# First edge stage of a graph network: packing over 512 edges at once

## The chip, the cores and the metric

The kernel runs on one core of a Trainium2 chip. The metric is the time on the device in microseconds (us), the median of several executions. Before the change it is 5549.26 us (three runs, 5548.88 to 5553.06).

## The reference

The reference runs four graph layers over 50,000 nodes and 50,000 edges, 128 features wide, each with a layer norm and ReLU ahead and a residual around. The edges are sorted by target. Only the first layer's edge part matters here:

```python
h = jnp.maximum(_layernorm(x, axis=-1), 0.0)
msg = jnp.concatenate([h[src], edge_attr_128], axis=-1) @ W1 + b1
msg_sum = jax.ops.segment_sum(msg, dst, num_segments=N)
deg = jax.ops.segment_sum(jnp.ones(...), dst, num_segments=N)
node_msg = msg_sum / jnp.maximum(deg, 1.0)[:, None]
```

## The kernel before, in words

Nodes and edges are worked on in 98 steps of 512, and a step is 4 tiles of 128 rows (TILES). The stages follow one another with a barrier between them: a preparation (`prepare`), then an edge stage and a node stage for each layer. Each stage is a software pipeline: every engine runs the same list of steps with its own lags (`each_step`), and the engines meet at semaphores. No planner sets the order; the code of each engine is its order.

The preparation computes lists on the core: the permuted gather indices (`idx_placed`), for each edge the values of `row_tab` (one over the degree, the slot of the last edge of a run, first edge, target), and `starts`, the number of runs ahead of each step. A run is a stretch of edges with one target. The lists go to tables in HBM, from which the stages load them.

In the first edge stage (`mean_edges`) a step i goes this way. SP loads the step's gather indices (L746); POOL gathers 512 node rows in four indirect DMAs (L678, in `gather`), into one of four slots; a slot is free again when h of four steps before is made. DVE takes the moments (L253, L260), ACT the square root (L268), DVE the scale (L278, L285), ACT makes h (L292). PE turns h (e_t, L883), ACT copies it (L842), PE forms the messages from edge features and h (e_m, L865, L867), ACT adds the bias (L848). DVE runs a scan along the edges that starts anew where a run begins (L794). PE turns the sums back (e_r, L875) and DVE scales them by one over the degree (L812).

Then comes the packing. Only the last edge of each run is kept, and kept rows are moved together. For this DVE makes 0/1 matrices, the picks (L803), which compare the slot of each edge with 1, 2, ...; PE multiplies them with the rows (e_c, L893 to L897), ACT copies the result (`e_packed`, L834), and SP stores it (L739). Before the change this is done in halves of 256 edges: three products for each, and two stores of 256 rows of 130 values. A store also writes rows behind its last run, and the next store begins there. So each store has to wait until the one before has landed: SP waits on `placed` in front of every store (L738). The row of the table at which a store begins is read from `starts` into a register.

SP's queue holds, for step i in this order: the index load, store of half 0 of step i - 14, edge features of step i - 4 (L756), the mask of the scan (`keep`, L761), the row values (L766), store of half 1. One slot set of PSUM takes the products (`ps_c`), so PE waits for ACT's copy of the step before. Behind the stage, `mean_nodes` reads the packed table (L937). A fill of a 25 MB table, started by the preparation on ACT's queue (L503), still runs during the first steps.

Of the kernel before, what the change touches and what calls it, by code (L numbers as in the profile page):

```python
# [16 lines left out]
P = 128  # L17
# [338 lines left out]
def build(nc, size, a, out, scratch):  # L356
    with ExitStack() as ctx:
        k = Kept(nc, ctx, size)

        prepare(nc, size, a, scratch, out, k)  # L360
        mean_edges(nc, size, a, scratch, k)
# [12 lines left out]

def prepare(nc, size, a, scratch, out, k):

    S = size.steps
    with Phase(nc, "prep") as ph:
# [27 lines left out]
        idx_placed = ph.sb("idx_placed", [P, S * 2 * TILES], I32)  # L406
# [37 lines left out]
        row_tab = ph.sb("row_tab", [P, S, LISTS * TILES], I32)  # L444
# [111 lines left out]
        def _(dve):  # L556
# [83 lines left out]
            dve.tensor_tensor(place_last[:, :], run_slot[:, :], last[:, :], ALU.mult)  # L640
# [63 lines left out]
def mean_edges(nc, size, a, scratch, k):  # L704
# [5 lines left out]
    with Phase(nc, "e0") as ph:  # L710
        idx, idx_in = ph.loaded("idx", [P, 2 * TILES], I32)
        edge, edge_in = ph.loaded("edge", [D, ROWS])
        keep, keep_in = ph.loaded("keep", [P, ROWS], BF16)
        row, row_in = ph.loaded("row", [P, LISTS * TILES], I32)
# [5 lines left out]
        pick, pick_ready = ph.made("pick", [P, HALVES, 3 * P])  # L720
# [12 lines left out]
        @block.sync  # L733
        def _(sp):
            def place_half(j, u, begins, h):

                if not (isinstance(j, int) and j == 0 and h == 0):
                    sp.wait_ge(placed, (j * HALVES + h) * 16)  # L738
                sp.dma_start(run_rows(scratch["mean_runs"], begins[h], HALVES),  # L739
                             at(packed, j)[:, HALVES * h:HALVES * h + HALVES, :]).then_inc(placed, 16)  # L740

            def body(i, u):
                if live(i, S):
                    if begun(i - 4):
                        sp.wait_ge(at(x_in, u), moved(i - 4, u, TILES))
# [16 lines left out]
                j = i - 8  # L762
                if live(j, S):
                    if begun(j - 4):
                        sp.wait_ge(res_ready, j - 3)
# [4 lines left out]
            sp.wait_ge(placed, HALVES * 16 * S)  # L770
# [12 lines left out]
        def _(dve):  # L783
            def body(i, u):
# [12 lines left out]
                if live(j, S):  # L797
                    dve.wait_ge(at(row_in, u - 9), moved(j, u - 9))
                    if begun(j - 2):
                        dve.wait_ge(pack_done, j - 1)  # L800
                    for t in range(TILES):
                        wide = P * (1 + t % HALVES)
                        ins = dve.tensor_scalar(at(pick, u - 9)[:, t // HALVES, P * (t % HALVES):P * (t % HALVES) + wide],  # L803
                                                k.place_row[:, 0:wide],
                                                at(row, u - 9)[:, LAST_SLOT * TILES + t:LAST_SLOT * TILES + t + 1].bitcast(F32),
                                                None, ALU.is_equal)
                    ins.then_inc(pick_ready, 1)
                    dve.tensor_copy(at(res, u - 9)[:, :, D:RUN_COLS].rearrange("p t n -> p n t"),
                                    at(row, u - 9)[:, FIRST_EDGE * TILES:(DST + 1) * TILES].bitcast(F32).rearrange(
                                        "p (n t) -> p n t", t=TILES))  # L810
                    dve.wait_ge(out_done, j + 1)
                    dve.tensor_tensor(at(res, u - 9)[:, :, 0:D], at(ps_r, u - 9)[:, :, :],  # L812
                                      spread(values(at(row, u - 9), INV_DEG), D), ALU.mult).then_inc(res_ready, 1)
# [9 lines left out]
        def _(act):  # L823
            def body(i, u):
# [4 lines left out]
                if live(j, S):  # L829
                    act.wait_ge(pack_done, j + 1)  # L830
                    if begun(j - 6):
                        act.wait_ge(placed, (j - 5) * HALVES * 16)
# [25 lines left out]
        def _(pe):  # L858
            def body(i, u):
# [26 lines left out]
                if live(j, S):  # L886
# [4 lines left out]
                    for b in range(HALVES):  # L891
                        low, high = HALVES * b, HALVES * b + 1
                        pe.matmul(ps_c[b][:, 0, :], at(pick, u - 10)[:, b, 0:P], at(res, u - 10)[:, low, :], start=True,  # L893
                                  stop=False)
                        pe.matmul(ps_c[b][:, 0, :], at(pick, u - 10)[:, b, P:2 * P], at(res, u - 10)[:, high, :],
                                  start=False, stop=True)
                        ins = pe.matmul(ps_c[b][:, 1, :], at(pick, u - 10)[:, b, 2 * P:3 * P],  # L897
                                        at(res, u - 10)[:, high, :], start=True, stop=True)
# [1841 lines left out]
```

## Time and profile before

| what | value |
|---|---|
| profiled execution, its time | 5553.06 us |
| its span | 5553.0 us |
| median of three runs | 5549.26 us |
| PE, DVE, ACT, POOL busy | 69%, 70%, 35%, 55% of the span |
| first edge stage | 72.38 us to 777.87 us |

The rows are from one profiled execution. Times in them are us from the start of the span, unless marked ns. PE is TensorE, PEld its weight loads, DVE VectorE, ACT ScalarE, POOL GpSimd, SP the engine that issues most transfers; "SPq" marks an issue in its queue. Each f32 product on PE shows as two matrix instructions. The arrow "<-" after idle time names what ended it. A few per cent of the records are missing.

### The profile page before, as it was taken

The numbers are of one execution on the slowest core, as the hardware profiler recorded it, in microseconds if no ns is written. First come the engines' busy times: TensorE is split into PE (matmuls) and PEld (weight loads), VectorE is DVE, ScalarE is ACT, GpSimd is POOL, SyncE is SP. The second block draws the span as 40 slices with busy tenths as digits, with TensorE's granted clock in tenths as the row PEclk, the third lists the DMA queues.
The fourth block names the chain that finished last, engine by engine and source line by source line (L and its number), as shares of the span: only waits on it lengthen the run. The fifth ranks groups of instructions, "written<-read, shape, count | busy, mean of one in ns | idle before, by whom it ended". The sixth has DMA issues, their size and how long they took to land. (4 is left out here: it accounts for less than half of the span.)

```text
span 5553.0 us, 78447 instructions
## 1 busy us (share of the span) xinstructions
PE 3832.7 (69%) x16966; PEld 2540.9 (46%) x16966; DVE 3883.1 (70%) x12531; ACT 1958.3 (35%) x4351; POOL 3037.0 (55%) x2764
## 2 busy tenths in 40 slices
PE   2767744332799996699755578878566798888830
PEld 1545533332477775544455566667422343333310
DVE  4766658884588876756655556666498788888756
ACT  1555523332122222255555522222166333333310
POOL 3666627776776600000377768888700677777730
PEclk9998865555899999999877779898799899999965
DMA  8666657774666627966676667777599111111149
GB/s 291 141 140 145 144 143 234 219 214 149 177 184 180 182 57 228 303 206 210 213 224 213 214 141 131 130 129 132 95 346 321 37 32 37 40 42 44 45 159 366
DMA packets 912565, 921.62 MB, mean 166 GB/s; under 512 B 164711, under 2 KB 615031, under 8 KB 912111
## 3 DMA queue, kind: packets, MB, share of 16 engines
q1 hardware_dynamic: 528378, 525.51, 32.9%
q10 hardware_dynamic: 251957, 246.40, 13.1%
q0 software_dynamic: 131904, 146.31, 13.0%
q14 instruction: 237, 1.94, 0.1%
q8 instruction: 89, 1.46, 0.1%
HBM read 525.03 MB, written 426.96 MB: 171 GB/s over the span
## 5 line engine op out<-in xcount | busy, mean ns | idle before, releaser
L689 POOL DMA_INDIRECT at_first_table<-n_h,n_first_edge x784 | 803.0, 1024 | 1124.8 <-POOLq L688 937.5
L2582 PE MATMUL e_m<-e_by_rel,rel_w 128*128 128x512 f32 x1568 | 718.3, 613 | 0.0
L678 POOL DMA_INDIRECT e_xs<-x_table,e_idx x392 | 377.1, 962 | 421.1 <-POOLq L677 307.1
L678 POOL DMA_INDIRECT e_x<-x,e_idx x392 | 410.3, 1047 | 247.6 <-POOLq L677 176.9
L678 POOL DMA_INDIRECT e_hs<-h_table,e_idx x392 | 420.7, 1073 | 176.4 <-POOLq L677 92.0
L2496 DVE SCALAR_TENSOR_TENSOR e_by_rel<-e_y,e_part_t 128x512 f32<-128x512 f32 x784 | 476.2, 679 | 32.6 <-PE e_y L2597 25.5
L689 POOL DMA_INDIRECT rel_sum_table<-e_res,scat_placed x392 | 396.7, 1012 | 149.6 <-POOLq L677 71.4
L2582 PEld LDWEIGHTS e_m<-e_by_rel,rel_w 128*128 128x128 f32 x1568 | 302.8, 199 | 346.1 <-issue 346.1
L970 PE MATMUL n_m<-n_mean,n_pick 128*128 128x129 f32 x784 | 204.8, 442 | 343.4 <-DVE n_pick L1035 343.4
L268 ACT ACTIVATE e_norm_std<-e_norm_moments,eps 128x4 f32<-128x4 f32 x196 | 58.3, 297 | 977.9 <-DVE e_norm_moments L260 977.9
L292 ACT ACTIVATE n_h<-n_x,n_norm_shift,n_norm_rstd 128x128 f32<-128x128 f32 x684 | 280.8, 482 | 311.0 <-issue 245.1
L700 POOL DMA_INDIRECT sum_table<-e_res,e_target x196 | 305.1, 1557 | 94.7 <-issue 56.7
L700 POOL DMA_INDIRECT sum_high_table<-e_res,e_target x196 | 316.9, 1617 | 61.1 <-issue 46.6
L970 PEld LDWEIGHTS n_m<-n_mean,n_pick 128*128 128x128 f32 x784 | 175.5, 329 | 372.6 <-DVE n_pick L1035 372.6
L253 DVE BATCH_NORM_STATS2 e_norm_stats<-e_x 128x6 f32<-128x128 f32 x392 | 85.4, 280 | 226.6 <-DMA e_x<-x,e_idx 226.6
L2066 PE MATMUL n_v<-ident,n_vt 128*128 128x128 f32 x392 | 85.2, 356 | 193.7 <-ACT n_vt L2032 193.0
L2294 PE MATMUL e_p<-w_node,e_hdt 128*128 128x128 f32 x784 | 121.5, 303 | 133.3 <-DVE e_hdt L2230 133.2
L893 PE MATMUL e_c<-e_res,e_pick 128*128 128x130 f32 x392 | 92.9, 323 | 161.8 <-ACT e_packed L834 158.1
L2327 PE MATMUL e_s<-e_same,e_msg 128*128 128x256 f32 x784 | 204.2, 408 | 0.0
L2269 ACT ACTIVATE e_gate<-e_g 128x512 f32<-128x512 f32 x98 | 58.5, 597 | 390.0 <-PE e_g L2307 388.2
L268 ACT ACTIVATE n_norm_std<-n_norm_moments,eps 128x4 f32<-128x4 f32 x294 | 86.2, 293 | 308.6 <-DVE n_norm_moments L260 308.1
L1528 PE MATMUL e_p<-e_pick,e_pv 128*128 128x256 f32 x784 | 187.8, 383 | 8.8 <-ACT e_att L1419 8.1
(398 smaller groups left out, 10133.0 us busy)
## 6 DMA issues: line engine op xcount, KB each, us to landing
x_table<-n_x ACTq DMA_DIRECT2D x244, 256.0 KB
n_x<-x_table SPq DMA_DIRECT2D x244, 256.0 KB
mean_runs_table<-e_packed SPq DMA_DIRECT2D x196, 130.0 KB
n_mean<-mean_runs_table SPq DMA_DIRECT2D x392, 65.0 KB
at_first_table<-zero ACTq DMA_DIRECT2D x1, 25088.0 KB, 85.4
e_edge<-edge128T SPq DMA_DIRECT2D x98, 256.0 KB
e_keep<-col_tab_table SPq DMA_DIRECT2D x196, 128.0 KB
n_x<-x SPq DMA_DIRECT2D x98, 256.0 KB
```

Source lines behind the costliest of these rows:

```text
L268: act.activation(at(self.std, u)[:, :], at(self.moments, u)[:, :, 1], ACT.Sqrt, bias=k.eps[:, :]).then_inc(self.std_done, 1)
L292: last = act.activation(out[:, t, :], x[:, t, :], func, bias=at(self.shift, u)[:, t:t + 1], scale=at(self.rstd, u)[:, t:t + 1])
L678: pool.indirect_dma_start(out=tile[:, t, :], out_offset=None, in_=table, in_offset=bass.IndirectOffsetOnAxis(ap=idx[:, col + t:col + t + 1 ...
L689: pool.indirect_dma_start(out=table, out_offset=bass.IndirectOffsetOnAxis(ap=idx[:, t:t + 1], axis=0), in_=tile[:, t, :], in_offset=None, ...
L700: pool.indirect_dma_start(out=table, out_offset=bass.IndirectOffsetOnAxis(ap=idx[:, t:t + 1], axis=0), in_=tile[:, t, :], in_offset=None, ...
L893: pe.matmul(ps_c[b][:, 0, :], at(pick, u - 10)[:, b, 0:P], at(res, u - 10)[:, low, :], start=True, stop=False)
L970: ins = pe.matmul(at(ps_m, u - 1)[t // HALVES][:, t % HALVES, :], at(pick, u - 1)[:, t, :], at(mean, u - 1)[:, t, 0:D + 1], start=True, st ...
L1528: ins = pe.matmul(flat(ps_p)[:, h * HALF:(h + 1) * HALF], at(pv, j)[:, t, :], at(pick, j)[:, t, :], start=(t % HALVES == 0), stop=(t % HAL ...
L2294: ins = pe.matmul(ps_p[:, t, :], at(hdt, u - 1)[:, t, :], k.w_node[:, :], start=True, stop=True)
L2327: ins = pe.matmul(flat(at(ps_s, u))[:, half], at(msg, u)[:, t, :], at(same, u - 2)[:, t, :], start=(t % 2 == 0), stop=(t % 2 == 1))
L2496: ins = dve.scalar_tensor_tensor(at(by_rel, u - 5)[:, r, :], flat(ps_y), float(r), at(part_t, u - 5)[:, :], ALU.is_equal, ALU.mult)
L2582: ins = pe.matmul(flat(at(ps_m, u - 6)), k.rel_w[:, r, :], at(by_rel, u - 6)[:, r, :], start=(r == 0), stop=(r == RELS - 1))
```

## The change

The halves go. DVE makes picks for the whole step: tile t is compared with the 128 (t + 1) slots that its rows can reach, so the four picks have 128, 256, 384 and 512 columns, in ten blocks of 128. PE forms ten products: output block b sums over the tiles t from b to 3. SP stores 512 rows at once and waits for the landing of one store a step. The slot of a last edge is counted from the first run of the step; the preparation computes it with one more operation. The tiles `idx_placed` and `row_tab` are kept in SBUF until the stage ends, and the stage takes its gather indices and its row values there; its two loads and their waits are gone. The tables in HBM are still written, for later stages.

```diff
+            done(dve.tensor_scalar(place_last[:, :], runs[:, :], runs[:, 0:1], 1.0, ALU.subtract, ALU.add))
+            dve.tensor_tensor(place_last[:, :], place_last[:, :], last[:, :], ALU.mult)
...
-        pick, pick_ready = ph.made("pick", [P, HALVES, 3 * P])
+        pick, pick_ready = ph.made("pick", [P, TILES * (TILES + 1) // 2, P])
+        pick_at = [t * (t + 1) // 2 for t in range(TILES)]
...
-                    sp.dma_start(at(idx, u)[:, :], idx_of(scratch, i)).then_inc(at(idx_in, u), 16)
                 w = i - 14
                 if live(w, S):
-                    begins = starts_of(nc, k, w, 0, HALVES)
+                    begin = starts_of(nc, k, w, 0, 1)[0]
                     sp.wait_ge(packed_ready, w + 1)
-                    place_half(w, u, begins, 0)
+                    if begun(w - 1):
+                        sp.wait_ge(placed, w * 16)
+                    sp.dma_start(run_rows(scratch["mean_runs"], begin, TILES), at(packed, w)[:, :, :]
+                                 ).then_inc(placed, 16)
...
-                    sp.dma_start(at(row, u)[:, :], row_values_of(scratch, j)).then_inc(at(row_in, u), 16)
-                if live(w, S):
-                    place_half(w, u, begins, 1)
...
-                    pool.wait_ge(at(idx_in, u), moved(i, u))
                     if begun(i - 4):
                         pool.wait_ge(h_ready, i - 3)
-                    gather(pool, at(x, u), a["x"], at(idx, u), 0, at(x_in, u), pool_turn, i)
+                    gather(pool, at(x, u), a["x"], idx, i * 2 * TILES, at(x_in, u), pool_turn, i)
...
-                    dve.wait_ge(at(row_in, u - 9), moved(j, u - 9))
+                    row = row_tab[:, j, :]
...
+                        ins = dve.tensor_scalar(
+                            at(pick, u - 9)[:, pick_at[t]:pick_at[t] + t + 1, :].rearrange("p b c -> p (b c)"),
+                            k.place_row[:, 0:P * (t + 1)],
+                            row[:, LAST_SLOT * TILES + t:LAST_SLOT * TILES + t + 1].bitcast(F32), None, ALU.is_equal)
...
+                    for b in range(TILES):
+                        for t in range(b, TILES):
+                            ins = pe.matmul(ps_c[b // HALVES][:, b % HALVES, :], at(pick, u - 10)[:, pick_at[t] + b, :],
+                                            at(res, u - 10)[:, t, :], start=(t == b), stop=(t == TILES - 1))
```

## Rows read from the trace of the kernel before

**Rows 1.** Busy time by stretch: us (count) of PE, PEld, DVE, ACT, POOL, PEclk, DMA share, GB/s.

```profile
128.00:190.00 62.00, 45.39 (x260) 31.83 (x258) 46.56 (x186) 36.66 (x95) 48.59 (x45) 1.00 0.63 139
200.00:700.00 500.00, 361.67 (x1816) 257.69 (x1815) 323.94 (x1286) 259.12 (x681) 317.72 (x303) 0.89 0.66 143
700.00:800.00 100.00, 44.60 (x229) 35.75 (x228) 42.14 (x147) 21.20 (x56) 2.06 (x4) 0.70 0.41 100
745.00:773.00 28.00, 2.97 (x12) 2.67 (x12) 1.68 (x6) 0.67 (x2) 0.00 (x0) 0.60 0.19 57
```

**Rows 2.** Waits of SP's queue, 200 to 700 us: total, times, longest.

```profile
SPq L738 <- DMA mean_runs_table<-e_packed: 141.4, 75, 2.6
SPq L739 <- DMA mean_runs_table<-e_packed: 62.8, 76, 1.8
```

**Rows 3.** Order in time, SP's queue, one step: start, us, line, operation.

```profile
405.63 0.40 SPq L739 DMA_DIRECT2D mean_runs_table<-e_packed  x1
...
408.48 0.40 SPq L739 DMA_DIRECT2D mean_runs_table<-e_packed  x1
408.92 0.47 SPq L746 DMA_DIRECT2D e_idx<-idx_table  x1
412.79 0.40 SPq L739 DMA_DIRECT2D mean_runs_table<-e_packed  x1
```

**Rows 4.** Groups by line, 128 to 190 us: busy us, mean ns, idle before.

```profile
L678 POOL DMA_INDIRECT e_x<-x,e_idx x45 | 48.9, 1087 | 13.7 <-issue 10.4 <-POOLq L677 3.0 <-ACT e_h L292 0.3
```

**Rows 5.** Order in time, SP's queue at the stage's end.

```profile
744.29 29.38 SPq L739 DMA_DIRECT2D mean_runs_table<-e_packed  x13
777.87 4.38 SPq L937 DMA_DIRECT2D n_mean<-mean_runs_table  x8
```

**Rows 6.** Order in time: gathers on POOL beside picks on DVE; the last gather.

```profile
168.51 1.60 POOL L678 DMA_INDIRECT e_x<-x,e_idx  x1 [0.30 <-POOLq L677]
169.28 1.02 DVE L803 TENSOR_SCALAR e_pick<-place_row,e_row 128x128 f32<-128x128 f32 x4
...
179.69 0.94 POOL L678 DMA_INDIRECT e_x<-x,e_idx  x1 [0.30 <-issue]
179.73 1.02 DVE L803 TENSOR_SCALAR e_pick<-place_row,e_row 128x128 f32<-128x128 f32 x4
...
700.38 0.94 POOL L678 DMA_INDIRECT e_x<-x,e_idx  x1 [0.31 <-issue]
```

**Rows 7.** Order in time at the stage's start: SP's queue, first gather, a later one.

```profile
72.38 4.07 SPq L746 DMA_DIRECT2D e_idx<-idx_table  x4
78.62 0.94 POOL L678 DMA_INDIRECT e_x<-x,e_idx  x1 [35.22 <-POOLq L677]
...
127.90 0.94 POOL L678 DMA_INDIRECT e_x<-x,e_idx  x1 [0.30 <-issue]
```

**Rows 8.** Groups by line, DVE in the preparation.

```profile
L653 DVE TENSOR_SCALAR prep_below<-prep_near,prep_block_first 98x128 f32<-98x128 f32 x4 | 1.1, 286 | 7.4 <-DMA prep_near<-search_table,prep_part_i 7.3
...
L642 DVE TENSOR_SCALAR prep_inv_deg<-prep_inv_deg,prep_carry 98x512 f32<-98x512 f32 x1 | 0.5, 486 | 0.0
```

**Rows 9.** Order in time, PE: a step at the full clock, one below it.

```profile
185.57 0.46 PE L893 MATMUL e_c<-e_res,e_pick 128*128 128x130 f32 x2 [1.75 <-ACT e_packed L834]
...
186.99 1.02 PE L865 MATMUL e_m<-e_edge,w_edge 128*128 128x512 f32 x2
...
189.14 0.60 PE L883 MATMUL e_t<-ident,e_h 128*128 128x128 f32 x4
...
402.76 0.77 PE L893 MATMUL e_c<-e_res,e_pick 128*128 128x130 f32 x2 [2.39 <-ACT e_packed L834]
403.33 0.64 PE L895 MATMUL e_c<-e_res,e_pick 128*128 128x130 f32 x2
...
405.49 1.29 PE L865 MATMUL e_m<-e_edge,w_edge 128*128 128x512 f32 x2
```

**Rows 10.** Order in time, DVE in the preparation.

```profile
49.56 0.29 DVE L653 TENSOR_SCALAR prep_below<-prep_near,prep_block_first 98x128 f32<-98x128 f32 x1 [7.29 <-DMA prep_near<-search_table,prep_part_i]
```

More of the change, by code:

```diff
@@ L358, in build @@
         k = Kept(nc, ctx, size)
-        prepare(nc, size, a, scratch, out, k)
-        mean_edges(nc, size, a, scratch, k)
+        with nc.sbuf_tensor("idx_placed", [P, size.steps * 2 * TILES], I32) as idx, \
+                nc.sbuf_tensor("row_tab", [P, size.steps, LISTS * TILES], I32) as row_tab:
+            prepare(nc, size, a, scratch, out, k, idx, row_tab)
+            mean_edges(nc, size, a, scratch, k, idx, row_tab)
         mean_nodes(nc, size, a, scratch, k)
@@ L372, in build, with prepare @@
             last_sum_nodes(nc, size, scratch, out, k, held)
-def prepare(nc, size, a, scratch, out, k):
+def prepare(nc, size, a, scratch, out, k, idx_placed, row_tab):
     S = size.steps
@@ L405, in prepare @@
         idx_part = ph.sb("idx_part", [P, S * 2 * TILES], I32)
-        idx_placed = ph.sb("idx_placed", [P, S * 2 * TILES], I32)
         keys = ph.sb("keys", [S, ROWS], I32)
@@ L443, in prepare @@
         carry = ph.sb("carry", [S, 3, 32])
-        row_tab = ph.sb("row_tab", [P, S, LISTS * TILES], I32)
         ps_a = ph.ps("a")
@@ L639, in _ @@
             done(dve.tensor_scalar(halves[:, 0:HALVES], first[:, ::HALF], -1.0, 1.0, ALU.mult, ALU.add))
-            dve.tensor_tensor(place_last[:, :], run_slot[:, :], last[:, :], ALU.mult)
+            done(dve.tensor_scalar(place_last[:, :], runs[:, :], runs[:, 0:1], 1.0, ALU.subtract, ALU.add))
+            dve.tensor_tensor(place_last[:, :], place_last[:, :], last[:, :], ALU.mult)
             done(dve.tensor_tensor(halves[:, HALVES:2 * HALVES], halves[:, 0:HALVES], tail[:, ::HALF], ALU.mult))
@@ L701, in add_rows, with mean_edges @@
                                 in_=tile[:, t, :], in_offset=None, compute_op=ALU.add).then_inc(sem, 16)
-def mean_edges(nc, size, a, scratch, k):
+def mean_edges(nc, size, a, scratch, k, idx, row_tab):
     S = size.steps
     with Phase(nc, "e0") as ph:
-        idx, idx_in = ph.loaded("idx", [P, 2 * TILES], I32)
         edge, edge_in = ph.loaded("edge", [D, ROWS])
         keep, keep_in = ph.loaded("keep", [P, ROWS], BF16)
-        row, row_in = ph.loaded("row", [P, LISTS * TILES], I32)
         x, x_in = ph.loaded("x", [P, TILES, D])
@@ L734, in _ @@
         def _(sp):
[L735 to L740, printed above, removed]
             def body(i, u):
-                if live(i, S):
-                    if begun(i - 4):
-                        sp.wait_ge(at(x_in, u), moved(i - 4, u, TILES))
-                    sp.dma_start(at(idx, u)[:, :], idx_of(scratch, i)).then_inc(at(idx_in, u), 16)
                 w = i - 14
                 if live(w, S):
-                    begins = starts_of(nc, k, w, 0, HALVES)
+                    begin = starts_of(nc, k, w, 0, 1)[0]
                     sp.wait_ge(packed_ready, w + 1)
-                    place_half(w, u, begins, 0)
+                    if begun(w - 1):
+                        sp.wait_ge(placed, w * 16)
+                    sp.dma_start(run_rows(scratch["mean_runs"], begin, TILES), at(packed, w)[:, :, :]
+                                 ).then_inc(placed, 16)
                 j = i - 4
@@ L761, in body @@
                     sp.dma_start(at(keep, u - 6)[:, :], keep_values_of(scratch, j)).then_inc(at(keep_in, u - 6), 16)
[L762 to L765, printed above, removed]
-                    sp.dma_start(at(row, u)[:, :], row_values_of(scratch, j)).then_inc(at(row_in, u), 16)
-                if live(w, S):
-                    place_half(w, u, begins, 1)
             each_step(body, S, 14)
-            sp.wait_ge(placed, HALVES * 16 * S)
+            sp.wait_ge(placed, 16 * S)
         @block.gpsimd
@@ L801, in body @@
                     for t in range(TILES):
[L802 to L806, printed above, removed]
+                        ins = dve.tensor_scalar(
+                            at(pick, u - 9)[:, pick_at[t]:pick_at[t] + t + 1, :].rearrange("p b c -> p (b c)"),
+                            k.place_row[:, 0:P * (t + 1)],
+                            row[:, LAST_SLOT * TILES + t:LAST_SLOT * TILES + t + 1].bitcast(F32), None, ALU.is_equal)
                     ins.then_inc(pick_ready, 1)
                     dve.tensor_copy(at(res, u - 9)[:, :, D:RUN_COLS].rearrange("p t n -> p n t"),
-                                    at(row, u - 9)[:, FIRST_EDGE * TILES:(DST + 1) * TILES].bitcast(F32).rearrange(
+                                    row[:, FIRST_EDGE * TILES:(DST + 1) * TILES].bitcast(F32).rearrange(
                                         "p (n t) -> p n t", t=TILES))
@@ L812, in body @@
                     dve.tensor_tensor(at(res, u - 9)[:, :, 0:D], at(ps_r, u - 9)[:, :, :],
-                                      spread(values(at(row, u - 9), INV_DEG), D), ALU.mult).then_inc(res_ready, 1)
+                                      spread(values(row, INV_DEG), D), ALU.mult).then_inc(res_ready, 1)
                 j = i - 1
@@ L831, in body @@
                     if begun(j - 6):
-                        act.wait_ge(placed, (j - 5) * HALVES * 16)
+                        act.wait_ge(placed, (j - 5) * 16)
                     for b in range(HALVES):
@@ L890, in body @@
                         pe.wait_ge(packed_ready, j)
[L891 to L898, printed above, removed]
+                    for b in range(TILES):
+                        for t in range(b, TILES):
+                            ins = pe.matmul(ps_c[b // HALVES][:, b % HALVES, :], at(pick, u - 10)[:, pick_at[t] + b, :],
+                                            at(res, u - 10)[:, t, :], start=(t == b), stop=(t == TILES - 1))
                     ins.then_inc(pack_done, 1)
```

## The prediction

> **What bounds the kernel now.** The span is a row of stages, one after the other, with a barrier between them; the change touches the preparation and the first edge stage, so I read only these. The table by stage came first [rows 1]. In the first edge stage (72 to 778 us, 98 steps of 512 edges) no compute engine is full: in 200 to 700 us PE is busy 361.67 of 500 us, DVE 323.94, ACT 259.12, POOL 317.72. So something else sets the step. The waits of SP's queue name it [rows 2]: SP waits for the store of packed runs twice in each step, 75 and 76 times in 500 us, 204 us together. The count gives the step: 500 / 76 = 6.58 us. The order in time shows how [rows 3]. SP issues half 0 (405.63), the loads, then half 1 (408.48) only when half 0 has landed, then the next step's index load (408.92), then half 0 again (412.79) only when half 1 has landed. Two store latencies in series are the step: 6.58 / 2 = 3.29 us for each. The gathers hang on the same queue, since the index load of a step stands behind the stores.
>
> Two stretches show the stage without that cover. From 128 to 190 us SP is still ahead, and there POOL sets the pace: 45 gathers in 48.9 + 13.7 us are 1.391 us each, 5.56 us for a step of four, at granted clock 1.00 [rows 1, 4]. And after the last gather (700.38 us [rows 6]) the stores still run for 76 us; the last 13 go one behind the other, (29.38 - 0.40) / 12 = 2.415 us each [rows 5], with the DMA engines busy 0.19 of the time [rows 1]. A store is latency: only about 0.46 us of its 2.4 us is data.
>
> **The change, part by part.**
>
> *One chained store instead of two.* A step issues 98 fewer stores in all, and each moves twice the data. The trace has no store of 512 rows. Lower bound: that of 256 rows, 3.29 us in the loaded queue. Upper bound: twice that, 6.58, as if latency grew with the bytes. The data part says otherwise: 0.46 us more when alone. In the loaded queue packets share the engines (0.66 busy [rows 1]), so I double that again and take 3.29 + 0.9 = 4.2 us, near the lower end. The chain is then no longer the last thing a step waits for, down to a step of 4.2 us.
>
> *Index and row values from SBUF.* Two of SP's six DMA issues in a step go, and the second store with its wait (0.40 to 0.47 us an issue [rows 3]); with three issues left, some 1.3 us, SP's queue is far from full. More important: POOL no longer waits for an index that stands behind a store; its one wait left is for the slot of four steps before. Nothing is moved past another transfer on POOL. The wait on the row values, ahead of the picks on DVE, goes as well. At the start the first gather comes at 78.62 us although SP was free at 72.38 us: the index load takes these 6.2 us [rows 7]. I put the new first gather at 72.7.
>
> *What is late next: POOL.* A gather undisturbed takes 0.94 us with 0.30 us to the next, 1.25 us: 5.0 us for a step. The rest up to 5.56 comes from DVE's picks: the gather of 168.51 takes 1.60 us and ends at 170.11, and the picks of 169.28 end at 170.30; the gather of 179.69 ends at 180.63 undisturbed, because the picks that began at 179.73 end at 180.75 [rows 6]. So a gather whose end would fall inside the picks is held until about 0.15 us before they end. That is 0.56 us of each step now.
>
> *The picks get wider.* 128 + 256 + 384 + 512 columns in place of 128 + 256 + 128 + 256, so 512 more. Comparable operations (one f32 value per partition, f32 in and out) take 286 ns for 128 columns and 486 ns for 512 [rows 8]: 0.52 ns a column, 0.27 us a step. DVE has the room (46.56 of 62 us at a step of 5.56 are 4.2 us; 4.45 after). But the time in which a gather can be held grows from 1.02 to 1.29 us. Lower bound of what that adds to POOL: nothing; upper: all of 0.27, where a gather is caught by it in each step, as the steps lock to each other. I take 0.24, nearer to the upper: POOL's step is 5.0 + 0.56 + 0.24 = 5.8 us.
>
> The Trainium skill has a rule on this that speaks against the change: SBUF — State Buffer, "SBUF: two separate sides", says that GpSimd and VectorE share one pair of ports, that an operation of VectorE in a two-port mode holds it exclusively, and that GpSimd then cannot write descriptors of its DMAs. Taken to its end, the rule holds POOL for all four picks in each step; the row of 179.69 shows a gather that ran beside picks for 0.9 us unharmed, so I weigh it as rival B and not as the forecast.
>
> *Ten products instead of six on PE.* At the full clock six products take 186.99 - 185.57 = 1.42 us, 0.237 each, and a whole step's PE work (185.57 to 189.14 + 0.60) is 4.17 us [rows 9]. Four more: 0.95, so 5.1 us of 5.8. What hides it is POOL's pace; the cover is only 0.7 us thick. At the low level a product takes 0.43 us (five in 405.49 - 403.33 [rows 9]), 1.82 times as much; with the granted mean of 0.89 [rows 1] the 5.1 becomes 5.7, still just under. In 128 to 190 us PE was busy 73% of the time, with gaps such as the 1.75 us ahead of 185.57, and kept 1.00; the low level of 403.33 came behind 2.39 us of idle PE [rows 9]. Less idle time should keep the clock up.
>
> *The extra operation in the preparation.* One f32 operation of 98 x 512, 0.49 us by the row of its kind [rows 8]. It stands ahead of the gather whose landing DVE awaits for 7.29 us [rows 10]; that hides it.
>
> *The sum*, in the profiled execution's own time. First gather 72.7; ten steps without picks at 5.0 (78.62 to 127.90 now holds about that many [rows 4, 7]) are 50; 88 steps at 5.8 are 510; so the last gather is out at 633, where it was 701. Then the pipeline empties: landing and norm 3.5; PE has three whole steps (15.4), two without transposes of h (9.0), three of e_r and e_c (8.5), two of e_c (4.8), 37.7; in these last five, too short to hide the eviction between them, some 0.7 each, 3.5; the last eviction 0.7 and the last store 2.4 + 0.5. With 1 us to the next stage as now, that stage loads at 682 and not at 777.87: 96 us less. The profiled execution took 5553.06 us (span 5553.0), so 5457; it is the longest of three, 3.8 us over their median, so against the median I say 5453.
>
> **Rivals.**
>
> *B, POOL held by all of the picks, or PE just over POOL.* 5.0 + 1.29 = 6.29 us a step: 43 us more, 5496. For it: the stretched gather shown ends with the picks, and PE's 5.7 at a clock of 0.89 leaves nothing for its waits. Against it: only 0.56 of 1.02 us is lost now.
>
> *C, the store takes time by its bytes.* 2 x 3.29 us: the chain of 98 stores lasts as long as that of 196 did, and only the 6 us of the start are gained: 5543, no change. Against it: 2.4 us for a store with 0.19 of the engines' time.
>
> *D, PE at the low level, slower.* PE becomes the bound and its clock drops. The end is at 777.9 again at (777.9 - 72.7 - 50 - 49) / 88 = 6.9 us a step; 5.1 us of PE work stretch to that when the low level holds 57% of the time (mean clock 0.72). The stretch 700 to 800 us shows 0.70 [rows 1], which would be 7.0 us a step and 5561. Against it: that stretch has idle PE, and a PE that is the bound is not idle. The Trainium skill's TensorE: Matmul & The Clock Gate, Part 1, has the throttle released by activity; by that, a PE that is the bound keeps the full clock, and D falls.
>
> *E, gathers and picks fall out of step.* Free of SP, POOL runs ahead of DVE by up to the four slots, and fewer gathers end inside picks: 5.4 us a step, 5418.
>
> **How the numbers follow.** Forecast (POOL paces, 5.6 to 6.05 us a step, 5435 to 5475) 0.60; B 0.17; E 0.12; C 0.06; D 0.05. Predicted 5453. The range 5415 to 5510 takes in E and B and leaves out C, D and the edges. About 0.2% (11 us) is what a measurement of this kernel can tell: faster 0.60 + 0.17 + 0.12 = 0.89, same 0.06 (C), slower 0.05 (D).
>
> **What the new profile would show.** SP's waits for the landing of the store are shorter than the step, or gone, with packed runs awaited instead. First gather near 72.7 us, last near 633, next stage at 682. POOL without long idle time before its gathers, and stretched gathers of up to 2 us ending with the picks. Granted clock in the stage above 0.89. The store from issue to landing near 4.2 us. The prediction is wrong if SP still waits for landings in each step (C), if PE is over 95% busy (B or D), or if DVE's wait for gathered rows is no longer what ends last in a step.

## The result, and the profile after

The changed kernel takes 5452.64 us (median of four runs, 5450.61 to 5459.43) against 5549.07 us (four runs of before, 5545.89 to 5553.06): ratio 0.983, 95% interval 0.9816 to 0.9843, so 96 us faster. The forecast was 5453. Its profiled execution took 5454.54 us, its span 5452.8. The next stage loads at 685.37 us in it and not at 777.87 [rows 5], which is 92.5 us; the whole rest of the program is 5452.8 - 685.37 = 4767.4 us after and 5553.0 - 777.87 = 4775.1 before. That rest was not changed, and in the profiled executions of the twelve experiments below it lies anywhere between 4763 and 4785 us, so I read its 7.7 us as scatter.

The table by stretch, first edge stage after (busy us and count of PE, PEld, DVE, ACT, POOL; granted clock, DMA share, GB/s), answers to [rows 1]:

```profile
130.00:190.00 60.00, 51.93 (x344) 41.04 (x343) 48.87 (x178) 36.42 (x96) 47.80 (x41) 1.00 0.67 155
200.00:600.00 400.00, 350.04 (x2205) 272.94 (x2203) 318.60 (x1171) 236.39 (x620) 314.80 (x278) 0.97 0.70 161
```

Every engine is denser than before and the granted clock rose from 0.89 to 0.97. The waits of SP's queue in 200 to 600 us (total, times, longest), against [rows 2]:

```profile
SPq L741 <- DMA mean_runs_table<-e_packed: 123.9, 69, 3.1
SPq L742 <- ACT e_packed L817: 119.9, 66, 4.4
```

One wait for a landing in each step is left, 1.80 us on average, and behind it SP now waits for packed runs as well (66 times in 69 steps): the store no longer ends last. The order on SP's queue (start, us, line, operation):

```profile
403.53 0.40 SPq L742 DMA_DIRECT2D mean_runs_table<-e_packed  x1
403.97 0.51 SPq L748 DMA_DIRECT2D e_edge<-edge128T  x1
404.52 0.43 SPq L753 DMA_DIRECT2D e_keep<-col_tab_table  x1
408.33 0.40 SPq L742 DMA_DIRECT2D mean_runs_table<-e_packed  x1
...
415.68 0.40 SPq L742 DMA_DIRECT2D mean_runs_table<-e_packed  x1
```

The last load is issued 404.52 + 0.43 - 403.53 = 1.42 us after the store. Then SP loads the row at which the next store begins into a register (0.42 us on average until that is done), and only then the 1.80 us of waiting begin. How long a store takes to land is told by the updates of its semaphore: in 200 to 600 us, 3.8 us on average from the issue of 512 rows to the last of the 16 updates. The 256 rows of the kernel before took 3.1 us in 200 to 700 us; the 3.29 us of the prediction run from one issue to the next and hold 0.2 us of SP's own work. At the end of the stage, where the DMA engines are busy 0.19 and 0.25 of the time, it is 2.3 us for 256 rows before (745 to 777 us) and 3.2 for 512 after (654 to 684 us). The steps are uneven: 4.80 us, then 7.35. The groups of POOL and of DVE's scan in 200 to 600 us (busy us, mean ns, idle before), against [rows 4], give the mean and who sets it:

```profile
L679 POOL DMA_INDIRECT e_x<-x,idx_placed x278 | 317.7, 1143 | 85.5 <-issue 45.1 <-POOLq L678 22.1 <-ACT e_h L292 18.3
...
L778 DVE TENSOR_TENSOR_SCAN e_run<-e_keep,e_run,e_msg 128x512 f32<-128x512 bf16 x69 | 87.8, 1273 | 0.5 <-issue 0.5
```

There is one scan in a step: 69 in 400 us are 5.80 us. The gathers with the 0.31 us between them fill 403 us, so POOL works with hardly a pause, and four gathers are 4 x (1.143 + 0.308) = 5.80 us. What waits for whom in the same 400 us (engine, tile, line, awaited; total, times, longest):

```profile
ACT e_norm_std L268 <- DVE e_norm_moments L260: 161.7, 68, 5.2
DVE e_norm_stats L253 <- DMA e_x<-x,idx_placed: 66.0, 30, 3.7
...
PE e_c L876 <- ACT e_packed L817: 47.9, 26, 3.4
```

DVE's longest waits are for gathered rows, but 30 times in 69 steps and up to 3.7 us: it does a step or two back to back and then stands until POOL has caught up, which is where 4.80 and 7.35 us come from.

Start and end of the stage in order of time, against [rows 5] and [rows 7]:

```profile
72.81 0.94 POOL L679 DMA_INDIRECT e_x<-x,idx_placed  x1 [29.67 <-POOLq L678]
...
129.60 1.71 POOL L679 DMA_INDIRECT e_x<-x,idx_placed  x1 [0.30 <-POOLq L678]
...
633.96 0.94 POOL L679 DMA_INDIRECT e_x<-x,idx_placed  x1 [0.30 <-issue]
...
654.01 26.70 SPq L742 DMA_DIRECT2D mean_runs_table<-e_packed  x8
685.37 4.38 SPq L916 DMA_DIRECT2D n_mean<-mean_runs_table  x8
```

The first gather is at 72.81, all but one (115.27 us, 1.51 us long) are undisturbed up to the one of 129.60, the last one is out at 634.90, and the pipeline empties in 50.5 us.

**What stretches a gather.** The forecast blamed the picks. The order in time of one step of the kernel after shows something else:

```profile
402.39 1.27 DVE L778 TENSOR_TENSOR_SCAN e_run<-e_keep,e_run,e_msg 128x512 f32<-128x512 bf16 x1
402.75 1.67 POOL L679 DMA_INDIRECT e_x<-x,idx_placed  x1 [0.30 <-POOLq L678]
403.58 1.41 DVE L786 TENSOR_SCALAR e_pick<-place_row,row_tab 128x128 f32<-128x128 f32 x4
404.72 1.08 POOL L679 DMA_INDIRECT e_x<-x,idx_placed  x1 [0.30 <-issue]
...
407.20 1.27 DVE L778 TENSOR_TENSOR_SCAN e_run<-e_keep,e_run,e_msg 128x512 f32<-128x512 bf16 x1
407.36 1.86 POOL L679 DMA_INDIRECT e_x<-x,idx_placed  x1 [0.30 <-POOLq L678]
```

The held gathers end at 404.42 and 409.22, in the middle of the picks (these run to 404.99); what they share is the scan ahead of the picks, which ends at 403.66 and 408.47: both end 0.75 or 0.76 us behind it. Before, the scan that belongs to the held gather of [rows 6] was this, in order of time on DVE:

```profile
168.09 1.27 DVE L794 TENSOR_TENSOR_SCAN e_run<-e_keep,e_run,e_msg 128x512 f32<-128x512 bf16 x1
```

It ends at 169.36, and the gather ends at 170.11: 0.75 us later, too. That the picks ended at 170.30 was a coincidence of their length. The start of the stage shows it without any picks, as the pipeline reaches the scan two steps before them. From the kernel before, in order of time:

```profile
120.66 1.19 DVE L794 TENSOR_TENSOR_SCAN e_run<-e_keep,e_msg 128x512 f32<-128x512 bf16 x1
120.69 1.91 POOL L678 DMA_INDIRECT e_x<-x,e_idx  x1 [0.30 <-POOLq L677]
...
129.99 1.02 DVE L803 TENSOR_SCALAR e_pick<-place_row,e_row 128x128 f32<-128x128 f32 x4
```

The first scan of all holds a gather until 122.60, 0.75 us behind its own end at 121.85, and the first picks run 7 us later. So the trace from which the forecast was made already spoke against the picks. In the kernel after, the held gather of 115.27 ends 0.75 us behind the first scan, 9 us ahead of the first picks (125.79).

Over all gathers of a long stretch I counted those that have started 0.21 us before a moment at which the scan runs (from 0.27 us into it, in e10 from 0.24, to its end; these offsets are fitted on the traces), and of these the held ones (over 1.00 us where an undisturbed gather takes 0.94). The table is my own grouping of rows; "other" are holds outside the scan, nearly all short.

| kernel, stretch in us | held / caught | longest hold | held over 0.8 us | median end behind the scan | other, sum | hold in a step |
|---|---|---|---|---|---|---|
| before, 130 to 700 | 65 / 70 | 0.99 us | 18 | 0.76 us | 6, 0.6 us | 0.44 us (0.56 in 128 to 190) |
| after, 150 to 630 | 74 / 79 | 0.98 | 44 | 0.75 | 78, 10.8 | 0.79 |
| e4, 150 to 600 | 60 / 66 | 0.95 | 40 | 0.75 | 82, 29.2 | 0.98 |
| e6, 150 to 600 | 69 / 70 | 1.00 | 9 | 0.76 | 1, 0.1 | 0.45 |
| e8, 150 to 590 | 48 / 57 | 0.96 | 5 | 0.75 | 28, 3.9 | 0.38 |
| e9, 150 to 600 | 70 / 71 | 1.11 | 52 | 0.85 | 7, 1.2 | 0.75 |
| e10, 150 to 590 | 43 / 69 | 1.05 | 9 | 0.75 | 34, 4.6 | 0.37 |
| e11, 150 to 570 | 0 / 79 | none | 0 | - | 42, 5.1 | 0.06 |
| e12, 150 to 580 | 0 / 73 | none | 0 | - | 59, 5.6 | 0.06 |

### The profile page after: what moved, and what is told of

It reads as the page before. It is cut to its first block and busy times, and to the rows that moved or that the text cites. A ratio compares the mean times of both kernels' runs of the same rounds, so it can differ in the third digit from the quotient of the medians.

```text
span 5452.8 us, 79430 instructions
## 1 busy us (share of the span) xinstructions
PE 3870.7 (71%) x17750; PEld 2598.2 (48%) x17750; DVE 3919.2 (72%) x12532; ACT 1959.5 (36%) x4351; POOL 3070.9 (56%) x2764
## 5 line engine op out<-in xcount | busy, mean ns | idle before, releaser
L679 POOL DMA_INDIRECT e_x<-x,idx_placed x392 | 440.9, 1125 | 150.9 <-issue 65.8
L876 PE MATMUL e_c<-e_res,e_pick 128*128 128x130 f32 x1960 | 248.9, 284 | 65.7 <-ACT e_packed L817 65.4
L876 PEld LDWEIGHTS e_c<-e_res,e_pick 128*128 128x128 f32 x1960 | 236.2, 197 | 75.0 <-issue 75.0
L2353 PE MATMUL n_z<-n_low,ident 128*128 128x512 f32 x196 | 108.2, 634 | 122.4 <-ACT n_zn L292 81.7
```

Source lines behind the costliest of these rows:

```text
L679: pool.indirect_dma_start(out=tile[:, t, :], out_offset=None, in_=table, in_offset=bass.IndirectOffsetOnAxis(ap=idx[:, col + t:col + t + 1 ...
L876: ins = pe.matmul(ps_c[b // HALVES][:, b % HALVES, :], at(pick, u - 10)[:, pick_at[t] + b, :], at(res, u - 10)[:, t, :], start=(t == b), s ...
L2353: pe.matmul(flat(at(ps_z, u)), k.ident[:, :], flat(at(low, u)), start=True, stop=False)
```

## The experiments

Theory S: the latencies of two stores in series set the old step. Theory H: the picks hold the gathers, as forecast. Theory N, formed when H fell: the scan holds them. Edits are against the kernel after, but for e2, which is made from the kernel before. Ratios are to the kernel before on the same chip, with their 95% intervals; steps are a stretch divided by the scans in it.

**e1: two chained stores of 256 rows again, index and row values still in SBUF.**

```diff
+                        sp.wait_ge(placed, w * HALVES * 16)
+                    sp.dma_start(run_rows(scratch["mean_runs"], begin, HALVES), at(packed, w)[:, 0:HALVES, :]
 ...
+                    sp.wait_ge(placed, (w * HALVES + 1) * 16)
+                    sp.dma_start(run_rows(scratch["mean_runs"], begin + HALF, HALVES), at(packed, w)[:, HALVES:TILES, :]
```

> The kernel after, but SP stores each step's 512 packed rows as two stores of 256, the second behind the loads and only when the first has landed, as before; picks, products, indices and row values stay as after. Theory S (two store latencies in series were the step): the step goes back to two latencies, 6.2 to 6.6 us, and the time to 5510 to 5545 us. Rival G (the gathers stood behind the stores in SP's queue through their index load; that was the loss, not the chain itself): with the index in SBUF the stage stays at 5.8 us a step, 5450 to 5465 us, and the stores only lag.

Measured: 5547.32 us, ratio 0.9973 (0.9964 to 0.9983); 60 scans in 400 us, a step of 6.67 us. SP's waits in 200 to 600 us:

```profile
SPq L741 <- DMA mean_runs_table<-e_packed: 164.5, 60, 3.7
SPq L756 <- DMA mean_runs_table<-e_packed: 77.6, 60, 1.9
```

Both waits for a landing are back in each of the 60 steps, and the next stage loads at 777.17 us, where before it was 777.87. The other parts of the change move nothing in this stage as long as the chain has two links. The time lies 2 us above the range of theory S and far from G's. There is no trace of the kernel before from this chip, where its median was 5562.94 us, so where the 15 us between the two medians lie is open.

**e2: the kernel before with its indices in SBUF, and nothing else.**

```diff
-                    sp.dma_start(at(idx, u)[:, :], idx_of(scratch, i)).then_inc(at(idx_in, u), 16)
-                    pool.wait_ge(at(idx_in, u), moved(i, u))
-                    gather(pool, at(x, u), a["x"], at(idx, u), 0, at(x_in, u), pool_turn, i)
+                    gather(pool, at(x, u), a["x"], idx, i * 2 * TILES, at(x_in, u), pool_turn, i)
```

> The kernel before with one part of the change: gather indices stay in SBUF, their load is gone; halves, two stores, six products and the load of row values stay. Theory S: the chain of 196 stores still ends last; only the start is 6 us earlier and one issue a step is out of the queue: 5525 to 5545 us. Rival G: the gathers run free, and most of the 96 us comes: 5450 to 5475 us.

Measured: 5549.04 us, ratio 0.9973 (0.9963 to 0.9983), a step of 6.67 us; first gather at 74.74. SP's waits in 200 to 600 us:

```profile
SPq L737 <- DMA mean_runs_table<-e_packed: 154.1, 59, 3.9
SPq L738 <- DMA mean_runs_table<-e_packed: 50.0, 57, 1.4
```

With the index off the queue the gathers no longer stand behind the stores, and the step does not get shorter (the next stage loads at 783.29). The stores bound it by themselves. The time is 4 us above the range of theory S, and G's is 75 us away.

**e3: the kernel after with the index load on SP again.**

```diff
+                    if begun(i - 4):
+                        sp.wait_ge(at(x_in, u), moved(i - 4, u, TILES))
+                    sp.dma_start(at(idx, u)[:, :], idx_of(scratch, i)).then_inc(at(idx_in, u), 16)
+                    pool.wait_ge(at(idx_in, u), moved(i, u))
```

> The kernel after, but the gather indices are loaded from HBM for each step by SP again, ahead of the store. Theory S: the single store leaves SP time, POOL still sets the pace: the first gather is 6 us later and the step stays at 5.8 to 5.9 us: 5455 to 5475 us. Rival G: the index load behind the store's wait holds the gathers: 5490 us or more.

Measured: 5461.51 us, ratio 0.9815 (0.9798 to 0.9831); first gather at 78.67, a step of 5.71 us (70 scans in 400 us). SP's waits in 200 to 600 us:

```profile
SPq L740 <- DMA e_x<-x,e_idx: 87.0, 37, 4.1
...
SPq L746 <- DMA mean_runs_table<-e_packed: 48.9, 38, 2.3
```

SP stands in 37 steps for a gather's landing before it may load an index, and loses nothing by it. The gain in the step is whole with the index still loaded, so it comes from the one store; the index in SBUF moves the start, by 78.67 - 72.81 = 5.9 us, and no more.

**e4: the picks as tensor_tensor, slot column broadcast along the row.**

```diff
-                        ins = dve.tensor_scalar(
+                        ins = dve.tensor_tensor(
 ...
-                            row[:, LAST_SLOT * TILES + t:LAST_SLOT * TILES + t + 1].bitcast(F32), None, ALU.is_equal)
+                            row[:, LAST_SLOT * TILES + t:LAST_SLOT * TILES + t + 1].bitcast(F32).broadcast_to(
+                                [P, P * (t + 1)]), ALU.is_equal)
```

> The kernel after, but the picks are made by an operation of two tensors (the slot of each edge as a second operand, repeated along the row) instead of one with a value per partition; a 128x512 operation of that kind took 0.69 us in the node stage against 0.47 for the pick of 512 columns, so the four together get longer, 1.41 to some 1.7 us. Theory H (gathers are held by the fast form of the pick, 0.8 us a step): gathers go back to 0.94 us and POOL to 5.0 us a step; then PE (5.1) and DVE (4.8 + 0.3) come last, 5.2 to 5.4 us a step, 5400 to 5425 us. Rival (a gather is held by whatever DVE does for as long as it does it): stretches grow to over 1 us a step, 5455 to 5490 us.

Measured: 5472.95 us, ratio 0.9837 (0.9821 to 0.9853), a step of 5.97 us; four picks take 1.67 us. That is the time of the rival, and H's gain did not come. The long holds end 0.75 us behind the scan as before (table). A second hold of about 0.4 us is new, at the end of the picks, where an operation with two tensors in SBUF now runs too.

**e5: the four cross-half products are left out of PE** (so the sums over runs that cross the middle of a step are missing).

```diff
+                        ends = min(b // HALVES * HALVES + HALVES, TILES)
+                        for t in range(b, ends):
```

> The kernel after, leaving out the four products between the halves of a step (those of the later two tiles with the first two output blocks), so PE has six products a step as before and the packed rows lack those parts. Theory (POOL sets the pace, PE is hidden): 5.8 us a step as after, only the emptying of the pipeline is shorter: 5435 to 5455 us. Rival (PE just over POOL sets it): up to 0.95 us a step less, 5370 to 5400 us.

Measured: 5453.83 us, ratio 0.9831 (0.9815 to 0.9847), beside 0.983 for the whole change; PE is busy 313.04 instead of 350.04 us in 200 to 600. PE's 0.95 us of added work is hidden: rivals B and D, as far as they rest on PE, fall.

**e6: only the diagonal 128 columns of each pick are written from the third step on** (the other blocks of the picks keep what the first two steps left in them).

```diff
+                        low = 0 if j < 2 else t
-                            at(pick, u - 9)[:, pick_at[t]:pick_at[t] + t + 1, :].rearrange("p b c -> p (b c)"),
-                            k.place_row[:, 0:P * (t + 1)],
+                            at(pick, u - 9)[:, pick_at[t] + low:pick_at[t] + t + 1, :].rearrange("p b c -> p (b c)"),
+                            k.place_row[:, P * low:P * (t + 1)],
```

> The kernel after, leaving out the wider part of the picks from the third step on (only the block on the diagonal is compared, four times 128 columns; the other blocks keep old values). Theory H (gathers are held by the picks): with 512 instead of 1280 columns, some 0.9 instead of 1.41 us, POOL loses 0.3 to 0.5 us a step instead of 0.8: 5.3 to 5.5 us, 5405 to 5430 us. Rival (the holding has nothing to do with how long the picks are): 5.8 us, 5450 us.

Measured: 5433.55 us, ratio 0.9792 (0.9776 to 0.9809), a step of 5.41 us. The step is in H's range, the time 4 us above it. The order in time does not show H's mechanism:

```profile
401.63 1.27 DVE L778 TENSOR_TENSOR_SCAN e_run<-e_keep,e_run,e_msg 128x512 f32<-128x512 bf16 x1
402.22 1.44 POOL L679 DMA_INDIRECT e_x<-x,idx_placed  x1 [0.30 <-issue]
402.82 0.89 DVE L787 TENSOR_SCALAR e_pick<-place_row,row_tab 128x128 f32<-128x128 f32 x4
```

The picks shrank from 1.41 to 0.89 us, yet the gather ends at 403.66, again 0.76 us behind the scan (402.90). Across the stretch the longest hold is unchanged (1.00 us) and 69 of 70 caught gathers are held; only the spot at which the gathers meet the scan has moved. The number is near H's, and H is not borne out by it.

**e7: e4 and e5 together** (the same products are missing).

```diff
-                        ins = dve.tensor_scalar(
+                        ins = dve.tensor_tensor(
 ...
+                        ends = min(b // HALVES * HALVES + HALVES, TILES)
+                        for t in range(b, ends):
```

> Picks by the operation of two tensors, and the four products between the halves left out (packed rows lack those parts). If with such picks alone PE's 5.1 us is what comes last, the step falls to POOL's or DVE's 5.0 to 5.1 us, 5380 to 5400 us, and below the run with such picks and ten products by 10 us or more; if DVE is last, both are equal but for some 8 us of the emptying.

Measured: 5478.99 us, ratio 0.9872 (0.9856 to 0.9889), a step of 5.97 us as in e4. The gain that was expected of taking work off PE did not come: PE is not what ends last with the slower picks either.

**e8: the two short operations that prepare a scale stand between scan and picks.**

```diff
+                j = i - 1
+                if live(j, S):
+                    norm.scale_of(dve, j, u - 1, h_ready)
 ...
-                j = i - 1
-                if live(j, S):
-                    norm.scale_of(dve, j, u - 1, h_ready)
```

> The kernel after; in DVE's order the two small operations of the norm's scale (L278, L285, 0.35 us) stand between the scan and the picks instead of behind the last operation on the rows. Theory N (the scan holds the gathers: one that reaches its point 0.2 us after its start while the scan runs goes on only when the scan has ended, and ends 0.75 us after it): the held gathers still end 0.75 us after the scan, step 5.7 to 5.9 us, 5440 to 5465 us. Theory H (the picks hold them): the ends move 0.35 us later against the scan, with the picks, and the step changes with the phase.

Measured: 5425.87 us, ratio 0.9796 (0.9778 to 0.9814), a step of 5.35 us. In order of time:

```profile
405.68 1.27 DVE L778 TENSOR_TENSOR_SCAN e_run<-e_keep,e_run,e_msg 128x512 f32<-128x512 bf16 x1
406.47 1.24 POOL L679 DMA_INDIRECT e_x<-x,idx_placed  x1 [0.30 <-issue]
407.14 1.40 DVE L789 TENSOR_SCALAR e_pick<-place_row,row_tab 128x128 f32<-128x128 f32 x4
```

The gather ends at 407.71, 0.76 us behind the scan (406.95), with the picks still running until 408.54, 0.8 us later. On the ends H is refuted and N holds. The time came out faster than expected: fewer gathers were caught (57 in 82 steps), which neither theory had foreseen.

**e9: two of the picks ahead of the scan, two behind it.**

```diff
+                j = i - 9
+                if live(j, S):
 ...
+                    for t in range(HALVES):
 ...
-                    for t in range(TILES):
+                    for t in range(HALVES, TILES):
```

> The kernel after; in DVE's order the picks of 128 and 256 columns stand ahead of the scan, those of 384 and 512 behind it. Theory N: the scan runs some 0.45 us later against the landing of the rows and misses the gather that it catches now; few gathers are held, POOL falls to 5.0 to 5.3 us, PE's 5.1 us is what ends last: 5.1 to 5.4 us a step, 5400 to 5425 us. Theory H: the first two picks are as early as the scan was, gathers are held on both sides of it: 5.6 us or more, 5435 us or more.

Measured: 5462.62 us, ratio 0.9855 (0.9837 to 0.9874), a step of 5.76 us. Of the caught gathers 70 of 71 are held, to 0.85 us behind the scan. The time is the one that H gave (5435 us or more), and N's was missed: I had expected the gathers to fall out of the scan's way, and they stayed in it, 52 of them held over 0.8 us. Where they end goes with N, though 0.1 us later than elsewhere, which is not explained.

**e10: scan behind all of the picks and the copy.** The scan's block of code, unchanged, stands below that of the picks:

```diff
-                j = i - 7
-                if live(j, S):
-                    dve.wait_ge(msg_ready, j + 1)
 ...
+                j = i - 7
+                if live(j, S):
+                    dve.wait_ge(msg_ready, j + 1)
 ...
                 j = i - 9
                 if live(j, S):
                     dve.wait_ge(out_done, j + 1)
```

> The kernel after; in DVE's order all picks and the copy stand ahead of the scan, so it runs some 1.5 us later against the landing. Theory N: it lies between the points of two gathers or catches one early in its run; held gathers still end 0.75 us after the scan; 5.1 to 5.5 us a step, 5400 to 5430 us. Theory H: the picks, 1.27 us earlier, catch another gather of the step, and the loss stays: 5.6 us or more.

Measured: 5421.34 us, ratio 0.9785 (0.9769 to 0.9802), a step of 5.35 us. The long holds went with the scan to its new place: 43, all ending 0.75 us behind it, nine of them 1.05 us long. The other 26 of the caught, whose moment lies 0.27 to 0.28 us into the scan, passed unharmed, and a step loses 0.37 us instead of 0.79.

**e11: the scan reads the messages in PSUM, where PE leaves them, and not ACT's copy in SBUF** (the first bias, which this copy adds, is left out).

```diff
-                    dve.tensor_tensor_scan(at(run, u - 7)[:, :], at(keep, u - 7)[:, :], at(msg, u - 7)[:, :], before,
+                    dve.tensor_tensor_scan(at(run, u - 7)[:, :], at(keep, u - 7)[:, :], flat(at(ps_m, u - 7)), before,
```

> The kernel after, but the scan reads the messages where PE wrote them, in PSUM, and not ACT's copy in SBUF (the copy is still made); this leaves the first layer's bias out of the sums. PE's next messages wait for the scan instead of the copy. Theory N, with two operands in SBUF as what makes the scan hold: no gather is held by it; POOL 5.0 to 5.2 us, PE's 5.1 us ends last: 5.1 to 5.4 us a step, 5395 to 5425 us. Rival (any scan holds gathers, wherever its operands are): 5.8 us, 5440 to 5460 us.

Measured: 5407.69 us, ratio 0.9763 (0.9747 to 0.978), a step of 5.07 us. In order of time:

```profile
404.15 1.27 DVE L778 TENSOR_TENSOR_SCAN e_run<-e_keep,e_run,e_m 128x512 f32<-128x512 bf16 x1
404.23 0.95 POOL L679 DMA_INDIRECT e_x<-x,idx_placed  x1 [0.30 <-POOLq L678]
```

The scan is as long as ever, the gather starts 0.08 us into it and ends inside it, after 0.95 us. Of 79 gathers that the scan would have caught none is held. What the scan reads, not that it runs, is the point: with one of its two large operands in PSUM it holds nothing. The table of 200 to 580 us then shows the next bound:

```profile
200.00:580.00 380.00, 369.11 (x2364) 286.45 (x2364) 340.57 (x1259) 262.50 (x666) 280.23 (x292) 1.00 0.75 181
```

PE is busy 369.11 of 380 us at granted clock 1.00: the 5.1 us of the forecast's PE term.

**e12: the same with the whole computation.** The bias, repeated over the partitions in the preparation (b1_rep), is added where the rows are scaled.

```diff
-                    dve.tensor_tensor(at(res, u - 9)[:, :, 0:D], at(ps_r, u - 9)[:, :, :],
-                                      spread(values(row, INV_DEG), D), ALU.mult).then_inc(res_ready, 1)
+                        ins = dve.scalar_tensor_tensor(at(res, u - 9)[:, t, 0:D], at(ps_r, u - 9)[:, t, :],
+                                                       values(row, INV_DEG)[:, t:t + 1], k.b1_rep[:, :],
+                                                       ALU.mult, ALU.add)
```

> The whole computation with the scan reading messages in PSUM: ACT's copy of the messages is gone, and the bias is added where DVE scales the turned sums (four operations of 128 columns with a value per partition and a replicated bias, in place of one of 512). Theory N: no gather is held by the scan; PE's 5.0 us ends last, DVE has some 0.3 us a step more (4.8): 5.05 to 5.25 us a step, ratio to the kernel before 0.974 to 0.979. Rival: the new operations read two rows of SBUF tiles and hold gathers in their turn, and DVE's longer step comes last: 5.4 us or more, ratio 0.980 to 0.984.

Measured: 5420.38 us, ratio 0.9784 (0.977 to 0.9797), against 0.983 for the change as it is; a step of 5.21 us. Table of 200 to 580 us:

```profile
200.00:580.00 380.00, 365.58 (x2311) 281.26 (x2309) 359.86 (x1442) 213.87 (x577) 277.38 (x289) 1.00 0.74 177
```

No gather is held by the scan (0 of 73), POOL has room, and now PE (96%) and DVE (95%) are full together: four operations of 0.34 us take the place of one of 0.68. Its interval lies below that of the change and overlaps that of e10.

## Why the prediction came out

**The bound, right.** Two latencies in series set the old step: e1 brings it back by the stores alone, e2 cannot shift it by the index alone. Rival C (time by bytes) falls: 512 rows land in 3.8 us and not in 6.6. One sign of being wrong was put badly: SP does still wait for a landing in each step (69 of 69), but packed runs are awaited behind it in 66 of them, and the step is POOL's.

**Store of 512 rows, close, by two errors that offset each other.** 3.8 us to land and not 4.2. I had added 0.9 us, and the landings grew by 0.7. At the end of the stage they grew by 0.9 us (2.3 to 3.2) and not by 0.46, and the loaded queue did not double the growth. Nothing hung on it, as POOL's step was above either value.

**Start, right.** 72.81 for 72.7; in e3, with the index load back, it is 78.67.

**POOL late next, right; what holds it, wrong.** This is the step that failed: "The rest up to 5.56 comes from DVE's picks", and with it "held until about 0.15 before they end". The scan ahead of the picks holds the gathers, and only while both its large operands lie in SBUF (e11, e12). I had compared the end of one gather with the end of the operation that ran just then, and had not looked at the one before it; the gather of 120.69, held before any pick had run, would have told the two apart. The sentence on the Trainium skill leaned on the same mistake: of SBUF — State Buffer, "SBUF: two separate sides", it used the half on two-port modes. The same sentence of that page also lets a VectorE operation with two SBUF inputs, if it starts first, take the shared ports for its whole duration, against a GpSimd operation that reads SBUF. By that the scan, with mask and messages in SBUF, is the culprit from the start; the trace agrees, with 74 of 79 caught gathers held after and 0 of 79 when the messages are read from PSUM. That a gather reads its index column about 0.2 us after its start is only inferred, from where the holds begin.

**The wider picks, 0.24 us: right in number, by luck.** The time in which a gather can be caught did not grow (longest hold 0.99 before, 0.98 after, 1.00 with narrow picks). What the picks lengthen is DVE's own step: four take 1.41 instead of 1.02 us (0.39 more, forecast 0.27), and scans that follow each other without a wait are 4.80 us apart (402.39 to 407.20) instead of 4.40 (163.69 to 168.09). In these kernels a gather held by a scan ends 0.75 us behind it; so when the next scan holds one too, three gathers (3 x 1.245 = 3.74 us) and the holds must fill one such interval. That makes 4.40 - 3.74 = 0.66 us of hold before (measured 0.66, the gather of 168.51), 4.25 - 3.74 = 0.51 in e6 (0.50), 4.80 - 3.74 = 1.06 after (0.92 and the 0.14 of the gather behind it), 5.07 - 3.74 = 1.33 in e4 (0.91 + 0.41). Such pairs are about half of the steps after (40 of 83), and over all steps the hold grew from 0.56 to 0.79 us: POOL's step from 5.56 to 5.80. Four kernels fit this, but it was worked out after the runs, no run was made to test it, and e8 and e10, at 4.7 to 4.8 us, do not stay locked. Why they do not is open, and so this account is argued and not shown.

**PE, right.** 5.1 us forecast; in the step of 403.50 the sum is 4.9, e5 shows that it is hidden, and e11 makes it the bound at 5.07. The clock rose to 0.97, as argued from the idle time, and in e11 a PE that is busy 369 of 380 us has 1.00. Rival D falls. Of TensorE: Matmul & The Clock Gate, Part 1, in the Trainium skill the prediction took that activity releases the throttle; the row of e11 agrees.

**The preparation's extra operation, right.** SP starts into the stage at 72.03 us, before it was 72.38 [rows 7]; the 0.49 us do not show.

**The sum.** Last gather out at 634.9 for 633, emptying 50.5 for 49, next stage at 685.4 for 682. Ten steps were to run undisturbed; it was 45 gathers, some 11 steps, with one held among them. Rival B's 6.29 us did not appear; E's 5.4 did, in e6, e8 and e10, by less time lost to the scan. So the time was met with a step whose cause was wrong: the measured 0.56 us carried the forecast, whatever its cause. That the addition of 0.24 came out was luck: it was worked out from a time of catching that did not grow.

## What to carry to other kernels

Where a store of each step waits for the one before, count links and not bytes: halving the links was worth nearly all of the 96 us, and the 0.7 us that doubling the bytes added to a landing was hidden. When an instruction is stretched, compare its end with the ends of several operations over several cases before naming one: the right one keeps its distance. Look also for a case in which the suspect has not run yet. And when two engines hold each other, a change in either moves the phase in which they meet, and this can shorten a step without taking work away (e8 has the operations of the kernel after in another order, and its step is 5.35 us instead of 5.80).

## What the runs showed of the hardware

A scan of 128x512 with both large operands in SBUF stops an indirect DMA on GpSimd for up to 1.1 us of its 1.27 us (0.98 in the kernel after, 1.05 in e10, 1.11 in e9), and the DMA ends 0.75 us behind it (0.85 in e9); with one operand in PSUM it stops none (0 of 79 in e11, 0 of 73 in e12). At the end of the picks (a tensor and one value per partition) and the copy behind them a gather loses about 0.14 us in the kernel after; at the end of the same picks with two tensors in SBUF about 0.4 us (e4). In the loaded queue 512 rows landed in 3.8 us, 256 rows in 3.1.
